# A graph network with five gated rounds: the edges of the six largest tiles summed by a dense count matrix

## What was changed

Edges past chunk 688 (those of the six largest tiles, which come last in the order) are no longer gathered in the gated rounds. A matrix of counts, 6,250 sources by 750 destinations (18.75 MB in DRAM), is cleared by 50 stores in the sort and filled once by 96 scatters of single cells at the end of layer 0. In each round it is loaded in 25 pieces (two source tiles by six strips, 750 KB, with 256 KB of state rows), and at the end of a half turn TensorE multiplies three strips with two source tiles: 300 matmuls of 256 columns a round. The rounds have 740 visits in place of 832, which end in turn 23, while the gates of the 50 tiles still go on to turn 26. Late scatters are moved: 32 out of the sort, 44 out of layer 0, 18 more into each of the first four rounds, 4 more into the last. The sort key has other fields, and the node and relation words are unpacked from it. A helper on VectorE and TensorE (`count_far`, once, in turn 2 of layer 0: about 50 operations of at most 128 x 128) sorts the 96 columns of keys, and makes cell numbers and counts.

```diff
+STRIPS = 6
+FIRST_STRIP = TILES - STRIPS
+NEAR = -(-(EDGES // TILES * FIRST_STRIP) // SLOT)
+NEAR_VISITS = -(-(NEAR + TILES - 1) // HALF) * HALF
+FAR = COLS - NEAR
...
-LATE = 224
-LATE_LAYER0, LATE_LAYER1, LATE_ROUND, LATE_LAST = 44, 10, 28, 58
+LATE = 256
+LATE_LAYER0, LATE_LAYER1, LATE_ROUND, LATE_LAST = 0, 10, 46, 62
...
+            sp.wait_ge(blank_set, 1)
+            strips = T["dense"][0:CELLS].rearrange("(q p w) a -> q p (w a)", p=LANES, w=STRIP_WIDE)
+            for q in range(TILES):
+                sp.dma_start(strips[q], blank).then_inc(blanked, 16)
...
+    def parity(self, h):
+        return (h + h // 4) % 2 if self.first is None or self.first >= 2 else h % 2
+
+    def parts(self, b):
+
+        if self.first is not None and self.first < 2:
+            return (0, 1)
+        return (b,) if self.first is None or self.first < self.visits // RING else ()
+
+    def source_pair(self, b):
+        return 2 * self.first + b if self.first is not None and self.first < 2 else self.i + 2
...
+def turns(eng, rnd, body, rounds=1, tail=0, visits=CHUNKS):
+
+    whole = visits // RING
     for i in range(3):
-        body(Turn(eng, rnd, i, rounds))
-    with eng.Fori(3, TURNS - 1) as i:
-        body(Turn(eng, rnd, i, rounds))
-    body(Turn(eng, rnd, TURNS - 1, rounds))
-    for i in range(TURNS, TURNS + 1 + tail):
-        body(Turn(eng, rnd, i, rounds))
+        body(Turn(eng, rnd, i, rounds, visits))
...
-            late.scatter(pool, LATE_LAYER0, 1)
+            pool.wait_ge(cells_ok, 1)
+            for c in range(FAR):
+                pool.indirect_dma_start(
+                    out=T["dense"], out_offset=bass.IndirectOffsetOnAxis(ap=cell_i[:, c:c + 1], axis=0),
+                    in_=count[:, c:c + 1], in_offset=None).then_inc(celled, 16)
+            pool.wait_ge(celled, 16 * FAR)
...
+            def count_far():
+                pe.wait_ge(far_step, KEY_KEPT - 1)
+                pe.transpose(far_ps[0][0:FAR, :], K["far_key"], K["ident"][:]).then_inc(far_ps_ok, 1)
...
+                of, to = carried_t[:], key
+                for apart in (64, 32, 16, 8, 4, 2, 1):
+                    (low, high), (least, most) = (
+                        (v[:, :, 0, :], v[:, :, 1, :])
+                        for v in (a.rearrange("p (n two k) -> p n two k", two=2, k=apart) for a in (of, to)))
+                    step(dve.tensor_tensor(least, low, high, ALU.min))
+                    step(dve.tensor_tensor(most, low, high, ALU.max))
+                    of, to = to, of
+                assert step.done == KEYS_SORTED
+                step(dve.memset(same_t[:], 0.0))
+                step(dve.tensor_tensor(same_t[:, 1:SLOT], key_t[:, 1:SLOT], key_t[:, 0:SLOT - 1], ALU.is_equal))
+                step(dve.tensor_tensor_scan(runs, same_t[:, 0:SLOT], K["ones"][0:FAR, :], 0.0, ALU.mult, ALU.add))
...
             def body(turn):
+                if turn.first == 2:
+                    count_far()
...
-                gather_rows(pool, K, S, table, STATE, 0, rnd)
-                late.scatter(pool, LATE_ROUND if rnd < LAST else LATE_LAST, 3 + rnd)
+                gather_rows(pool, K, S, table, STATE, 0, rnd, NEAR)
+                late.scatter(pool, LATE_ROUND if rnd < LAST else LATE_LAST, 2 + rnd)
...
+            def near_half(turn, b, n, rnd):
+                h = 4 * b + n
+                at, need = rows_of(nc, pe, K, turn, h, NEED_NEAR)
+                pe.wait_ge(S.onehot, turn.half(h + 1))
+                pe.wait_ge(S.landed, need + rnd * NEAR_HALVES)
+                if n == 0:
+                    pe.wait_ge(S.added, turn.chunk(h * HALF) + CREDIT)
+                    pe.wait_ge(dadded, (turn.dense_before(b) - 1) * STRIP_PART + CREDIT)
+                elif n == 1:
+                    pe.wait_ge(dadded, turn.dense_before(b) * STRIP_PART + CREDIT)
+                else:
+                    pe.wait_ge(S.added, turn.chunk((h - 1) * HALF) + CREDIT)
+                sum_chunks(pe, K, S, slots_of(prod, turn.parity(h)), at, h, STATE)
+
+            def dense_half(turn, b, part, rnd):
+                parity = (turn.parity(4 * b + 3) + 1) % 2 if len(turn.parts(b)) == 1 else part
+                second = len(turn.parts(b)) == 2 and part == 1
+                pe.wait_ge(S.added, turn.chunk((4 * b + (4 if second else 3)) * HALF) + CREDIT)
+                pe.wait_ge(dloaded, (rnd * SOURCE_PAIRS + turn.source_pair(b)) * 32 + 32)
+                slots = slots_of(prod, parity)
+                for j in range(STRIP_PART):
+                    at = (part * STRIP_PART + j) * LANES
+                    for q in range(2):
+                        last = pe.matmul(slots[j][0:LANES, :], counts[:, q, at:at + LANES], sources[:, q, :],
+                                         start=(q == 0), stop=(q == 1))
+                last.then_inc(dsummed, 1)
...
-                            if turn.chunks():
-                                sum_half(nc, pe, K, S, prod, turn, 4 * b + n, STATE, rnd)
+                            if turn.chunks(4 * b + n):
+                                near_half(turn, b, n, rnd)
...
+                        for part in turn.parts(b):
+                            dense_half(turn, b, part, rnd)
+                turns(pe, rnd, body, rounds, visits=NEAR_VISITS)
...
+            def load_pair(rnd, pair):
+                table = T["state"][rnd % 2].rearrange("(t p) w -> p t w", p=LANES)
+                if not isinstance(pair, int) or rnd * DENSE_HALVES + 2 * pair > 0:
+                    act.wait_ge(dsummed, 2 * pair + rnd * DENSE_HALVES)
+                act.dma_start(sources[:], table[:, bass.ds(2 * pair, 2), :]).then_inc(dloaded, 16)
+                act.dma_start(counts, strips[:, bass.ds(2 * pair, 2), :]).then_inc(dloaded, 16)
+
+            def load_next(turn, b, rnd):
+                if turn.first == 0 and b == 0 or not turn.parts(b):
+                    return
+                if len(turn.parts(b)) == 2 or b == 0:
+                    load_pair(rnd, turn.source_pair(b))
+
+            def first_pair(rnd):
+                for q in range(2):
+                    act.wait_ge(stored[q], rnd * STORED + 16)
+                load_pair(rnd, 0)
...
+            def near_half(turn, b, n, numbers=None, following=True):
+                h = 4 * b + n
+                cols = columns_of_half(nc, dve, K, turn, h)
+                if n == 0:
+                    dve.wait_ge(dadded, turn.dense_before(b) * STRIP_PART + CREDIT)
+                add_chunks(dve, S, slots_of(prod, turn.parity(h)), cols, turn, h, into)
+                if turn.chunks(h + AHEAD):
+                    build_onehots(dve, K, S, (h + AHEAD) % ONEHOTS, turn.column((h + AHEAD) * HALF, HALF), numbers)
+                elif following and not turn.chunks(h + 1):
+                    build_first(dve, K, S, numbers)
+
+            def dense_half(turn, b, part):
+                parity = (turn.parity(4 * b + 3) + 1) % 2 if len(turn.parts(b)) == 1 else part
+                cols = numbers_of(nc, dve, DVE, K["slot_col1"], FIRST_STRIP + part * STRIP_PART, STRIP_PART,
+                                  (TILES - 1) * SLOT)
+                number = turn.dense_before(b, part)
+                dve.wait_ge(dsummed, number + 1)
+                dve.wait_ge(S.added, turn.chunk((b + 1) * GROUP) + CREDIT)
+                for j in range(STRIP_PART):
+                    dve.wait_ge(dadded, number * STRIP_PART + (j + CREDIT))
+                    sums, of = into(cols[j], slots_of(prod, parity)[j])
+                    dve.tensor_tensor(sums, sums, of, ALU.add).then_inc(dadded, 1)
...
+            code, own = K["rec"][:, 1, :], ONE_HOT_NONE
+            border = slice(NEAR, NEAR_VISITS)
+            dve.tensor_single_scalar(code[:, border], code[:, border], own, ALU.add).then_inc(masked, 1)
+            dve.wait_ge(masked, 1)
+            dve.scalar_tensor_tensor(code[:, border], K["iota_row"][:, 1:NEAR_VISITS - NEAR + 1], K["cut"][:],
+                                     code[:, border], ALU.is_lt, ALU.mult).then_inc(masked, 1)
+            dve.wait_ge(masked, 2)
+            dve.tensor_single_scalar(code[:, border], code[:, border], own, ALU.subtract).then_inc(masked, 1)
+            need = K["visits"][NEED_PART:NEED_PART + 1, :]
+            dve.tensor_single_scalar(need[:, NEED_NEAR:NEED_NEAR + NEAR_VISITS // HALF],
+                                     need[:, 0:NEAR_VISITS // HALF], float(NEAR_HALVES), ALU.min).then_inc(need_made, 1)
+            dve.wait_ge(masked, 3)
...
```

More of the change, by code:

```diff
@@ L54 @@
 GATHERED = -(-EDGES // SLOT)
+STRIPS = 6
[3 more added lines that the diff above has]
+FAR = COLS - NEAR
+ONE_HOT_NONE = 8192.0
+STRIP_WIDE = STRIPS * LANES
+CELLS = NODES * STRIP_WIDE
+CELL_AT = (PLACE_AT + FIRST_STRIP) * LANES
+STRIP_PART = STRIPS // 2
+SOURCE_PAIRS = TILES // 2
+DENSE_HALVES = 2 * SOURCE_PAIRS
+NEAR_HALVES = NEAR // HALF
+NEED_NEAR = CHUNKS // HALF
+assert NEAR % HALF == 0 and NEAR % TAIL == 0 and STRIPS % 2 == 0
 RELAY_LAG = 2
@@ L149, in tables @@
```

(88 more changed lines are left out.)

210 lines of the change are left out of this document (156 added, 54 removed).

## The computation

```python
x = ln(x + mean_over_edges(x[src] -> dst) @ W_l + ...)            # layer 0 (normalized)
x = ln(x + relu(segment_sum((x @ weight[type])[src] * w, dst)))   # layer 1
h = pad(x, 256)                                                   # layer 2, gated, 5 rounds
for Wl in W:
    agg = segment_sum((h @ Wl)[src], dst, num_segments=n)
    r = sigmoid(agg @ w_ir + h @ w_hr + b); z = sigmoid(agg @ w_iz + h @ w_hz + b)
    ng = tanh(agg @ w_in + b + r * (h @ w_hn + b))
    h = (1 - z) * ng + z * h
x = ln(x + mlp(concat(h, x)))
x = ln(x + edge_mlp(x[src], x[dst], edge_attr))                   # layer 3
```

## Baseline

| | |
|---|---|
| time, median of 3 (lowest, highest) | 9376.44 us (9376.16, 9382.67) |
| span of the profiled execution | 9376.6 us |
| GpSimd (POOL) busy | 6864.0 us, 73% |
| TensorE (PE) busy | 6033.2 us, 64% |
| VectorE (DVE) busy | 5502.2 us, 59% |
| ScalarE (ACT) busy | 2575.0 us, 27% |
| mean granted clock of TensorE | 0.874 |

### One profiled run, no edit

How to read it: one execution, slowest core, us unless ns; L and a number is a source line. 1 busy time by engine, 2 the same in 40 slices (tenths; PEclk the granted TensorE clock), 3 DMA queues, 4 the chain that set the end, 5 groups by cost and what they waited for, 6 DMA issues and landing times. The chain is left out here.

```text
span 9376.6 us, 154355 instructions
## 1 busy us (share of the span) xinstructions
PE 6033.2 (64%) x34456; PEld 5079.5 (54%) x34457; DVE 5502.2 (59%) x13679; ACT 2575.0 (27%) x6583; POOL 6864.0 (73%) x7393
## 2 busy tenths in 40 slices
PE   0000255544444677767777777767776777789998
PEld 0000233333333566656665666656665666678887
DVE  9999344444444555545555555545554555556666
ACT  4223111113333111111111111111111333346665
POOL 1777777777777777777777777777777766677776
PEclk9999866665555899989998999989998999989999
DMA  2000222222222333333333333333333333312223
GB/s 68 7 7 16 57 79 79 79 83 64 59 60 59 104 111 111 111 98 111 111 111 99 111 111 111 112 97 112 111 111 97 109 98 98 100 51 64 64 63 54
DMA packets 377439, 786.62 MB, mean 84 GB/s; under 512 B 120398, under 2 KB 201395, under 8 KB 376732
## 3 DMA queue, kind: packets, MB, share of 16 engines
q0 software_dynamic: 289440, 677.19, 26.2%
q10 hardware_dynamic: 58500, 64.01, 2.2%
q1 hardware_dynamic: 29173, 42.12, 1.5%
HBM read 698.56 MB, written 84.29 MB: 83 GB/s over the span
## 5 line engine op out<-in xcount | busy, mean ns | idle before, releaser
L968 POOL DMA_INDIRECT rows<-state_table,rec x3910 | 3728.6, 954 | 1278.0 <-issue 1170.1
L1036 PE MATMUL l_prod<-rows,onehot 128*125 x11648 | 2960.7, 408 | 1788.7 <-DVE agg L1061 566.1
L1061 DVE TENSOR_TENSOR agg<-agg,l_prod 125x256 f32 (+2 forms) x5824 | 2235.3, 384 | 2838.6 <-PE l_prod L1036 1885.7
L1036 PEld LDWEIGHTS l_prod<-rows,onehot 128*125 128x125 f32 x11648 | 2219.6, 224 | 2328.2 <-issue 2100.9
L2023 POOL DMA_INDIRECT w_area<-xcol_table,l_slots x832 | 785.3, 944 | 264.3 <-issue 249.9
L968 POOL DMA_INDIRECT rows<-rel_table,rec x782 | 738.6, 944 | 247.7 <-issue 237.1
L968 POOL DMA_INDIRECT rows<-in_x_dram,rec x782 | 739.1, 945 | 240.7 <-issue 235.2
L446 POOL DMA_INDIRECT slots_table<-rec_stage,row_stage x560 | 581.8, 1039 | 171.5 <-issue 151.6
L1603 PE MATMUL l_rh<-state,w_area 128*128 x4000 | 620.9, 292 | 1.8 <-ACT l_ng L1741 1.8
L1603 PEld LDWEIGHTS l_rh<-state,w_area 128*128 128x128 f32 x4000 | 580.2, 211 | 17.0 <-ACT l_ng L1741 3.4
L1735 ACT COPY l_dd<-agg 125x256 f32 x250 | 101.1, 405 | 1707.5 <-PE l_trs L1656 1147.1
(11 more groups left out here) (361 smaller groups left out, 9370.6 us busy)
## 6 DMA issues: line engine op xcount, KB each, us to landing
rows<-state_table,rec POOLq DMA_INDIRECT x3910
rel_table<-l_relrow ACTq DMA_DIRECT2D x50, 500.0 KB
state_table<-l_row ACTq DMA_DIRECT2D x200, 125.0 KB
w_area<-xcol_table,l_slots POOLq DMA_INDIRECT x832
rows<-in_x_dram,rec POOLq DMA_INDIRECT x782
rows<-rel_table,rec POOLq DMA_INDIRECT x782
slots_table<-rec_stage,row_stage POOLq DMA_INDIRECT x560, 2.1
slots_table<-fill SPq DMA_DIRECT2D x8, 936.0 KB
```

The source lines that it names most:

```text
L968: pool.indirect_dma_start(out=K["rows"][:, r, 0:width], out_offset=None, in_=table, in_offset=bass.IndirectOffsetOnAxis(ap=K["rec"][:, c, ...
L1036: last = pe.matmul(p[0:LANES, 0:width], K["onehot"][:, h % ONEHOTS, k, :], rows[:, bass.ds(at[k], width)], start=True, stop=True)
L1061: dve.tensor_tensor(into, into, of, ALU.add).then_inc(S.added, 1)
```

## Forecast, written ahead of the run

GpSimd was taken to bound the first four gated rounds, with TensorE the next limit and already holding the last round. Rounds -160, last round +40, sort -43 and layer 0 +65 gave -98 us: 9278 us, between 9170 and 9400.

## Timing with the edit

The kernel now needs 1.7% less time.

The changed kernel takes 9219.45 us (median of four runs, 9214.55 to 9221.87), against 9376.3 us before: a ratio of 0.983, with a 95% interval of 0.9815 to 0.9843, so 157 us faster. The forecast was 9278 us, 98 us faster.

What follows compares the result with a forecast made beforehand.

Steps and rivals of the forecast that it cites:

- The dense work: Gated rounds, TensorE: 300 dense matmuls for 92 visits add 104 us a round; half turn 16.7 to 19.7 us.
- 900 us from a round's start to its last visit: First four gated rounds: 46 half turns of 19.7 us each, put at 900 us before the tail.
- The gates after the last visit: Tail of each of the first four gated rounds: seven tiles with only gates left, about 11 us each, 77 us.
- the round: Each of the first four gated rounds: 978 us in place of 1018 us, 40 us saved, four times 160 us.
- The last round: Last gated round, held by TensorE: pays most of the 104 us and saves what the tail hid, about 40 us more.
- The sort: End of the sort: 32 scatters fewer at 1.35 us each save 43 us.
- Layer 0: Layer 0: 96 cell scatters in place of 44 late ones, 52 x 1.25 us, 65 us longer.
- the counting hidden behind the gathers: Layer 0: VectorE's counting hides behind the gathers, with no time added for it.

## Afterwards

### Why the prediction held in direction and range, and where its steps failed

**The main cause.** The kernel became 157 us faster because GpSimd set the pace of the first four gated rounds, with 1.25 us for each gather or late scatter (these write records for the last layer), and each of these rounds lost 94 gathers. With the late scatters left where they were, the changed kernel took 9320.5 us, 56 us less than before: the four rounds took 178 us less and the last one 28 us less, and layer 0, with the 96 scatters that fill the count matrix, 144 us more. The other 101 us came with the late scatters that moved. The round's gathers now end 122 us sooner, but the last rows are still to be multiplied (18 us) and the gates of seven tiles to be done (94 us), which leaves a tail of 112 us; 18 more scatters a round fit into it for nothing, and the sort became 45 us and layer 0 some 55 us shorter by those that left.

**The dense work was to cost 104 us of TensorE a round: it costs no time.** A half turn is 16 visits (a visit is one chunk of gathered rows times its one-hot matrix) and the gates of one tile. The prediction added six dense matmuls (3 us) to a half turn of 16.7 us, and had TensorE at 19.7 us, slower than the gathers at 18.6 us. The size of the work was about right (six take 2.75 us). But it took a half turn for a sum of TensorE's work, and it is a chain through three engines in which TensorE waits. The dense matmuls stand where TensorE waits for VectorE, and a half turn that was not held up by rows took 17.1 to 18 us, still under 18.6 us. The 688 gathers took 862.1 us, 1.253 us each. With no dense work at all and the waits as before, the kernel took 9217.3 us, the same as with it. The forecast took 900 us from a round's start to its last visit (46 half turns of 19.7 us are 906 us, a small slip); it was 880 to 883 us. The room is used up, though: each dense matmul done twice made a half turn 19.5 to 20 us and the kernel 9543.5 us.

**The gates after the last visit were to take 77 us: they take 94 us.** This was the term that made up for the first. The prediction had 11 us for each of seven tiles, from TensorE's 9 us of work and some waiting. In the second round a tile takes 10.4 to 14.0 us, 12.8 us in the mean, and the store of the last one 4.5 us. A tile is that slow because TensorE, idle for 3.35 us at a time, works at half its clock for part of most tiles (granted clock 0.80, two matmuls 1.06 us where they take 0.61 us). With 12 matmuls that nobody reads in each wait the clock stayed at 1.00, a tile took 10.5 us, the seven with the store 78 us, and the kernel 9159.4 us, 60 us faster still. So the clock is the whole of what this term missed. The Trainium skill, in "TensorE: Matmul & The Clock Gate", under "What's actually happening", has that "the default state is throttled, and activity releases the throttle": the tail agrees, 0.80 without and 1.00 with the added activity. Since half turns were taken too long and the tail too short, the round came out nearly right, 978 us forecast, 974.6 us measured, by the luck of two errors that cancel.

**The last round was to lose 40 us: it gained 28 us.** This step failed outright. The prediction read TensorE as the limit there, since the gathers waited for it. It was busy for 830 of 1069 us only, and the half turn was a chain: 21.3 us before (ScalarE's copies of sums in the kernel before, first fence), 21.4 us after, with the dense matmuls in it (second fence).

```profile
7643.73 0.41 ACT L1735 COPY l_dd<-agg 125x256 f32 x1 [4.86 <-PE l_rest L1683]
7665.02 0.40 ACT L1735 COPY l_dd<-agg 125x256 f32 x1 [4.92 <-PE l_rest L1683]
```

```profile
7518.75 0.41 ACT L1954 COPY l_dd<-agg 125x256 f32 x1 [4.90 <-PE l_rest L1900]
7540.17 0.41 ACT L1954 COPY l_dd<-agg 125x256 f32 x1 [4.96 <-PE l_rest L1900]
```

Six half turns of the round now have no visits, and take 17.2 us each in place of 21.3 us: 6 x 4.1 = 25 of the 28 us. The dense matmuls even hold something up, the clock: with them taken out and the waits left as the change has them, TensorE was idle for 3.9 us in each half turn, the granted clock of the round's gathers fell from 0.99 to 0.86, a half turn took 23.9 us and the kernel 9320.2 us. With matmuls that nobody reads in their place, it took 9215.4 us. The same page of the Trainium skill, under "HAM oscillation — how this bites in real kernels", tells of a kernel whose waits between bursts of matmuls bring the slow clock back each time; the trace agrees: with the dense matmuls out, four matmuls behind that wait took 3.77 us, and with them 1.99 us.

**The sort was to save 43 us: it saved 44.8 us.** 32 scatters fewer at 1.35 us, at the end of a stage in which the other engines had been done for about 100 us.

**Layer 0 was to lose 65 us: it lost 86 us.** The 52 scatters more cost what was forecast, 1.26 us each, 65.5 us. The prediction had the counting hidden behind the gathers; the gathers took 13 us longer (979.5 to 992.5 us), and GpSimd's waits for free rows of the ring rose from 5.4 to 22.4 us, as the lists of waits of layer 0 show, before and after (us in all, times, the longest):

```profile
POOL rows L968 <- SPq L985: 5.4, 11, 2.4
```

```profile
POOL rows L1027 <- SPq L1046: 22.4, 23, 3.6
```

That VectorE's counting, about 50 short operations one behind the other in the third turn, is what kept the rows is not shown; no run left it out alone. The trace fits it, by a detour: the counting lasts from 1073.8 to 1090.5 us, but GpSimd waits for a row only from 1428 us on. In between, TensorE trails the gathers further than before: a fifth of the way through, a visit starts about 23 us after the gather at the same share, where it was 11 us, so the ring, 40 us long, is used up sooner. The other 7 us are the wait between the last scatter and layer 1, 17.0 us in place of 9.7 us; why it is longer stays open.

### What to carry to other kernels

Where engines pass work round in a chain, a stage's busy sum on one of them is no price list: measure the period of the chain (here ScalarE's copies, 21.4 us), find where in it the engine waits, and new work that fits there is free, until it no longer fits (six matmuls here, not twelve). When the stream that sets the pace ends sooner, what trails it becomes the tail, so price it by the distance from one tile to the next, with the clock that an idle TensorE will have. And look at once for work of the engine that now idles there: moving scatters into the tail gave 101 us, on top of the 56 us that the shorter stream left once the filling of the count matrix was paid.

### What the runs showed of the hardware that was not expected

- Work taken from TensorE made a stage longer: 139 us of matmuls out of the last round, and the round grew by 99 us, its granted clock falling from 0.99 to 0.86. Matmuls that nobody reads, in the same place, brought 105 us back.
- A scatter that writes single words, one for each of 128 rows, holds GpSimd as long as one of whole records (the late scatters' median is 958 ns too), as the changed kernel's list of durations (min/median/max ns) shows for the cell scatters:

```profile
L1275 POOL DMA_INDIRECT dense_table<-l_count,l_cell_i x96: 954/958/997, 1980.3 to 2100.3; - x96
```

- The loads of counts and sources raised the traffic of a round's gathers from 111 to 141 GB/s, and the gathers kept their 1.25 us.
